# Weight ternarization moved out of a stage of its own and into the attention and first-FFN stages

### What does this kernel compute?

```python
def weight_quant(w):
    scale = 1.0 / jnp.clip(jnp.mean(jnp.abs(w)), 1e-05)
    return jnp.clip(jnp.round(w * scale), -1.0, 1.0) / scale
def bitlinear158(x, w, b):
    xq = act_quant(rms_norm(x))          # 8-bit activations, scale per token
    return jnp.einsum('bsd,od->bso', xq, weight_quant(w)) + b

xn = layernorm(x)                         # 2048 tokens x 2048
q, k, v = rope(xn @ Wq), rope(xn @ Wk), xn @ Wv
s = softmax(causal(q @ k.T / sqrt(128))) @ v @ W_out
h = gelu(silu(bitlinear158(xn, w1, b1)))  # w1: 8192 x 2048
g = silu(bitlinear158(layer_norm(h), w2, b2))   # w2: 2048 x 8192
out = x + s * g
```

### What does the change do?

Stage W is gone. A function builds the same work for one matrix as a list of small pieces: a zeroing, a first load, one piece for each chunk's sum, one for the thresholds, another first load, one piece for each chunk's comparison and store; each chunk's piece also issues the next chunk's load. For w1 the list has 36 pieces, and the attention stage emits one after each of its 64 units (four pairs of key/value heads for each of 16 query tiles). For w2 it has 132, and F1 emits one after every second of its 256 units; what is left follows after the loop. The thresholds are no longer made with matmuls: the 128 partial sums are folded to 32 by two DMAs and two adds, gathered into one row through HBM, and the three results are written to HBM, doubled seven times there and loaded to all partitions, thirteen DMAs for each matrix, each waiting for the one before. The comparison writes its first result into the output buffer in place of a separate one.

```diff
-    b.phase = "W"
...
+    def make_w_thunks(wi, w_h, nch, F, nelem, wch, ternb):
...
+        def t_load(c):
+            buf = wch[c % 2]
+            b.wait("sync", st["ch_free"][c % 2])
+            st["loads"][c] = b.dma("sync", buf[:, 0:F],
+                                   w_h[c * 128:(c + 1) * 128, :])
+
+        def t_stat(c):
+            buf = wch[c % 2]
+            b.waits("vector", [st["loads"][c], st["z"]])
...
+                v.tensor_reduce(wacc[:, 2 + wi:3 + wi], buf[:, 0:F], AX.X,
+                                ALU.add, apply_absolute_value=True)
...
+            thunks.append(lambda c=c: (t_load(c + 1) if c + 1 < nch
+                                       else None, t_stat(c)))
+
+        def t_scales():
...
+            while n > 32:
+                h = n // 2
+                b.wait("gpsimd", prev)
+                ev_d = b.dma("gpsimd", wacc[0:h, col + 1:col + 2],
+                             wacc[h:n, col:col + 1])
+                b.waits("vector", [ev_d])
...
+            b.wait("gpsimd", ev_g1)
+            ev_g = b.dma("gpsimd", srow[0:1, SB:SB + 32], wfold_sc[wi, :])
+            b.wait("vector", ev_g)
...
+            while n < 128:
+                b.wait("gpsimd", prev)
+                prev = b.dma("gpsimd", wrep_sc[wi, n:2 * n, :],
+                             wrep_sc[wi, 0:n, :])
+                n *= 2
+            b.wait("gpsimd", prev)
+            prev = b.dma("gpsimd", wsc[:, 3 * wi:3 * wi + 3],
+                         wrep_sc[wi, :, :])
...
+        def t_tern(c):
+            buf = wch[c % 2]
+            tb = ternb[c % 2]
+            b.waits("vector", [st["loads"][c], st["wsc_done"],
+                               st["tern_free"][c % 2]])
...
+            st["ch_free"][c % 2] = ev_t
+            b.wait("gpsimd", ev_t)
...
+            st["tern_free"][c % 2] = b.dma("gpsimd", dst, src)
...
+                if w1_th:
+                    w1_th.pop(0)()
             q_free[qt % 2] = last_smm
+        while w1_th:
+            w1_th.pop(0)()
...
                 ui += 1
+                if w2_th and ui % 2 == 0:
+                    w2_th.pop(0)()
             w_free[ob % 2] = last_mm
+        while w2_th:
+            w2_th.pop(0)()
         b.barrier()
```

More of the change, by code:

```diff
@@ L143, in build_nc @@
     w1t_sc = scr("w1t_sc", [NOB, ND, 128, 512], BF16)
+    wfold_sc = nc.dram_tensor("wfold_sc", [2, 32], F32, kind="Internal").ap()
+    wrep_sc = nc.dram_tensor("wrep_sc", [2, 128, 3], F32,
+                             kind="Internal").ap()
     w2t_sc = scr("w2t_sc", [ND, NOC, 128, 128], BF16)
@@ L175, in build_nc @@
     b2cols = e(nc.sbuf_tensor("b2cols", [128, ND], F32))
+    srow = e(nc.sbuf_tensor("srow_w", [1, 96], F32))
+    wacc = e(nc.sbuf_tensor("wacc", [128, 8], F32))
     b.dma("sync", tri2[:], tri_h[:, :])
@@ L361, in build_nc @@
         pA_ps.close()
-    b.phase = "W"
[L364 to L390, removed]
-                    v.drain()
[L392 to L406, removed]
@@ new lines, in make_w_thunks, with t_zero, statw, fold @@
+    def make_w_thunks(wi, w_h, nch, F, nelem, wch, ternb):
+        st = {"ch_free": [None, None], "tern_free": [None, None],
+              "z": None, "wsc_done": None}
+        thunks = []
+        SB = 48 * wi
+        def t_zero():
+            st["z"] = b.do("vector", lambda v, wi=wi: v.memset(
+                wacc[:, wi:wi + 1], 0.0), mark="dv")
+        thunks.append(t_zero)
+        st["loads"] = {}
+        def t_load(c):
[6 more added lines that the diff above has]
+            b.waits("vector", [st["loads"][c], st["z"]])
+            def statw(v, buf=buf):
+                v.drain()
+                v.tensor_reduce(wacc[:, 2 + wi:3 + wi], buf[:, 0:F], AX.X,
+                                ALU.add, apply_absolute_value=True)
+                v.drain()
+                return v.tensor_add(wacc[:, wi:wi + 1], wacc[:, wi:wi + 1],
+                                    wacc[:, 2 + wi:3 + wi])
+            st["ch_free"][c % 2] = b.do("vector", statw, mark="dv")
+        for c in range(nch):
+            if c == 0:
+                thunks.append(lambda: t_load(0))
+            thunks.append(lambda c=c: (t_load(c + 1) if c + 1 < nch
+                                       else None, t_stat(c)))
+        def t_scales():
+            col = 4 + 2 * wi
+            b.wait("vector", st["ch_free"][(nch - 1) % 2])
+            prev = b.do("vector", lambda v: (
+                v.drain(),
+                v.tensor_copy(wacc[:, col:col + 1],
+                              wacc[:, wi:wi + 1]))[-1], mark="dv")
+            n = 128
+            while n > 32:
[4 more added lines that the diff above has]
+                b.waits("vector", [ev_d])
+                def fold(v, h=h, col=col):
+                    v.drain()
+                    return v.tensor_tensor(
+                        wacc[0:h, col:col + 1], wacc[0:h, col:col + 1],
+                        wacc[0:h, col + 1:col + 2], ALU.add)
+                prev = b.do("vector", fold, mark="dv")
+                n = h
+            b.wait("gpsimd", prev)
+            ev_g1 = b.dma("gpsimd", wfold_sc[wi, :],
+                          wacc[0:32, col:col + 1])
+            b.wait("gpsimd", ev_g1)
+            ev_g = b.dma("gpsimd", srow[0:1, SB:SB + 32], wfold_sc[wi, :])
+            b.wait("vector", ev_g)
+            def scals(v, nelem=nelem):
@@ L407, in scals @@
                 v.drain()
-                v.tensor_scalar_max(srow[0:1, 4 * wi + 3:4 * wi + 4],
-                                    srow[0:1, 4 * wi:4 * wi + 1], EPS)
+                v.reduce_sum(srow[0:1, SB + 32:SB + 33],
+                             srow[0:1, SB:SB + 32], AX.X)
                 v.drain()
-                v.tensor_scalar_mul(srow[0:1, 4 * wi + 1:4 * wi + 2],
-                                    srow[0:1, 4 * wi + 3:4 * wi + 4], 0.5)
-                return v.tensor_scalar_mul(
-                    srow[0:1, 4 * wi + 2:4 * wi + 3],
-                    srow[0:1, 4 * wi + 3:4 * wi + 4], -0.5)
@@ L416, in build_nc @@
[L416 to L456, removed]
@@ new lines, in scals @@
+                v.tensor_scalar_mul(srow[0:1, SB + 33:SB + 34],
+                                    srow[0:1, SB + 32:SB + 33], 1.0 / nelem)
+                v.drain()
+                v.tensor_scalar_max(srow[0:1, SB + 36:SB + 37],
+                                    srow[0:1, SB + 33:SB + 34], EPS)
+                v.drain()
+                v.tensor_scalar_mul(srow[0:1, SB + 34:SB + 35],
+                                    srow[0:1, SB + 36:SB + 37], 0.5)
+                v.drain()
+                return v.tensor_scalar_mul(
+                    srow[0:1, SB + 35:SB + 36],
+                    srow[0:1, SB + 36:SB + 37], -0.5)
@@ new lines, in t_scales @@
+            prev = b.do("vector", scals, mark="dv")
+            b.wait("gpsimd", prev)
+            prev = b.dma("gpsimd", wrep_sc[wi, 0:1, :],
+                         srow[0:1, SB + 34:SB + 37])
+            n = 1
+            while n < 128:
+                b.wait("gpsimd", prev)
+                prev = b.dma("gpsimd", wrep_sc[wi, n:2 * n, :],
+                             wrep_sc[wi, 0:n, :])
+                n *= 2
+            b.wait("gpsimd", prev)
+            prev = b.dma("gpsimd", wsc[:, 3 * wi:3 * wi + 3],
+                         wrep_sc[wi, :, :])
@@ L457, in build_nc @@
+            st["wsc_done"] = prev
             if wi == 0:
-                ev_c1 = b.do("vector", lambda v: (
+                b.waits("vector", [prev])
+                b.do("vector", lambda v: (
                     v.drain(),
[L460 to L464, removed]
@@ L465, in build_nc, with ternf @@
-        b.barrier()
-        pw.close()
-        pw_ps.close()
+                    v.tensor_scalar(c1c[:], m1c[:], wsc[:, 2:3],
+                                    1.0 / 127.0, ALU.mult,
+                                    ALU.mult))[-1], mark="dv")
+        thunks.append(t_scales)
+        def t_tern(c):
[3 more added lines that the diff above has]
+                               st["tern_free"][c % 2]])
+            def ternf(v, buf=buf, tb=tb, wi=wi):
+                v.drain()
+                v.tensor_single_scalar(tb[:, 0:F], buf[:, 0:F],
+                                       wsc[:, 3 * wi + 1:3 * wi + 2],
+                                       ALU.is_lt)
+                v.drain()
+                return v.scalar_tensor_tensor(
+                    tb[:, 0:F], buf[:, 0:F],
+                    wsc[:, 3 * wi:3 * wi + 1], tb[:, 0:F],
+                    ALU.is_gt, ALU.subtract)
+            ev_t = b.do("vector", ternf, mark="dv")
+            st["ch_free"][c % 2] = ev_t
+            b.wait("gpsimd", ev_t)
+            if wi == 0:
+                dst = w1t_sc[:, c, :, :].rearrange("ob d o -> d ob o")
+                src = tb[:, 0:F].rearrange("d (ob o) -> d ob o", ob=NOB)
+            else:
+                dst = w2t_sc[:, c, :, :].rearrange("dpc o dp -> o dpc dp")
```

(28 more changed lines are left out.)

### What does the profiler show before the change?

The page is one execution under the profiler, slowest core; times in us unless marked ns, Lnnn a source line. Parts: engine busy times, 40 slices in busy tenths (PEclk is TensorE's granted clock), DMA queues, the critical chain, the costliest instruction groups (busy, mean ns, idle before and its releaser), DMA issues.

```text
span 8615.4 us, 50715 instructions; the slowest of 8 cores (8506.1 to 8615.4 us)
## 1 busy us (share of the span) xinstructions
PE 4229.4 (49%) x18355; PEld 1836.1 (21%) x18696; DVE 2407.3 (28%) x2453; ACT 1612.4 (19%) x1427; POOL 1002.5 (12%) x564
## 2 busy tenths in 40 slices
PE   1100000065566567777899957950100102966967
PEld 0100000022222222222344423410000001422423
DVE  5565565413344311100122210012322322011011
ACT  1100000001100245556211121013333331000000
POOL 0001001100000000000011100004344342000000
PEclk9999999987788778888899988965555555987877
DMA  2198878802211100000333343111221222465454
GB/s 79 56 331 261 250 259 241 238 19 64 71 63 61 52 31 28 21 21 14 108 116 116 115 160 102 57 52 59 62 84 59 61 86 78 144 185 169 134 159 127
DMA packets 379517, 945.65 MB, mean 110 GB/s; under 512 B 49028, under 2 KB 278532, under 8 KB 346244
## 3 DMA queue, kind: packets, MB, share of 16 engines
q1 hardware_dynamic: 315528, 707.47, 26.1%
q0 software_dynamic: 63744, 234.91, 8.1%
HBM read 707.44 MB, written 234.88 MB: 109 GB/s over the span
## 4 chain that ended last, share of the span: by engine, by line
PE 46%; DMA 18%; DVE 14%; ACT 8%; issue 3%; POOLq 3%; POOL 3%; ACTq 1%; DVEq 1%; SPq 1%
PE pM L1236 11%; PE pF L843 10%; PE pO L917 5%; DMA wstg<-wkvq 3%; POOLq L1042 3%; POOL ab L1043 3%; DMA w2t_sc<-tern 3%; PE pA L626 3%; PE pB L626 3%; DMA w1t_sc<-tern 2%; DMA wch<-w2T 2%; DMA w2b<-w2t_sc 2%; DVE tern L442 2%; PE pAV L736 2%; DMA wch<-w1T 2%
## 5 line engine op out<-in xcount | busy, mean ns | idle before, releaser
L1236 PE MATMUL pM<-x2q,w2b 128*128 128x512 bf16 x4008 | 971.4, 405 | 58.8 <-DMA w2b<-w2t_sc 52.9
L843 PE MATMUL pF<-w1b,xq1b 128*128 128x512 bf16 x4014 | 881.5, 379 | 7.3 <-DMA w1b<-w1t_sc 2.8
L1098 PE MATMUL pT<-identb,xqt 128*128 128x128 bf16 x1024 | 127.6, 296 | 1363.3 <-DVE xqt L1084 1335.0
L726 ACT ACTIVATE Pp<-pS 128x1024 bf16<-128x1024 f32 x544 | 550.9, 1023 | 622.1 <-PE pS L711 370.9
L1236 PEld LDWEIGHTS pM<-x2q,w2b 128*128 128x128 bf16 x4096 | 418.0, 103 | 586.5 <-issue 313.3
L917 PE MATMUL pO<-woutb,abuf 128*128 128x512 bf16 x2007 | 441.4, 380 | 134.3 <-DMA abuf<-at_sc 132.1
L843 PEld LDWEIGHTS pF<-w1b,xq1b 128*128 128x128 bf16 x4096 | 401.1, 98 | 488.8 <-issue 7.0
L399 PE MATMUL pW<-onecol,wacc 128*1 128x1 f32 x4 | 0.4, 163 | 859.4 <-DVE wacc L395 859.4
L626 PE MATMUL pA<-xn_fm,wres 128*128 128x512 bf16 x1004 | 233.9, 390 | 313.3 <-ACT wres L609 312.3
L1098 PEld LDWEIGHTS pT<-identb,xqt 128*128 128x128 bf16 x1024 | 88.3, 126 | 1404.0 <-issue 1395.5
L854 DVE SCALAR_TENSOR_TENSOR htmp<-pF,c1c,b1bc 128x512 f32<-128x512 f32 x256 | 192.2, 751 | 696.7 <-PE pF L843 625.5
(11 more groups left out here) (167 smaller groups left out, 5307.8 us busy)
## 6 DMA issues: line engine op xcount, KB each, us to landing
wch<-w1T SPq DMA_DIRECT2D x32, 4096.0 KB
wch<-w2T SPq DMA_DIRECT2D x128, 1024.0 KB
h_sc<-hsil POOLq DMA_DIRECT2D x256, 256.0 KB, 2.4
hbF<-h_sc SPq DMA_DIRECT2D x16, 4096.0 KB
wstg<-wkvq SPq DMA_DIRECT2D x96, 512.0 KB
w1t_sc<-tern POOLq DMA_DIRECT2D x16, 2048.0 KB, 28.6
w2t_sc<-tern POOLq DMA_DIRECT2D x64, 512.0 KB, 8.0
w1b<-w1t_sc SPq DMA_DIRECT2D x16, 2048.0 KB
```

The costliest lines, as they stand in the source:

```text
L726: ev_e = b.do("scalar", lambda s, par=par: s.activation(Pp[par][:], pS[par][:], AF.Exp, scale=SC_ATT), mark="ac")
L843: ins = t.matmul(ps[:], xq1b[:, dc * T + qt * 128: dc * T + (qt + 1) * 128], wb_[:, dc * 512:(dc + 1) * 512], start=(dc == 0), stop=(dc == ...
L1236: ins = t.matmul(ps[:], wb2_[:, oc * 128:(oc + 1) * 128], x2q[:, oc * 512:(oc + 1) * 512], start=(oc == 0), stop=(oc == NOC - 1))
```

### How long did it take before?

| what | value |
| --- | --- |
| time, median of 2 runs | 8893.22 us (8889.46 to 8896.98) |
| the profiled execution's own time | 8616.97 us |
| its span (core 4, the slowest) | 8615.4 us |
| spans of the eight cores | 8506.1 to 8615.4 us |
| TensorE matmul busy | 4229.4 us, 49% |
| VectorE busy | 2407.3 us, 28% |
| ScalarE busy | 1612.4 us, 19% |
| GpSimd busy | 1002.5 us, 12% |
| HBM read and written | 707.44 MB and 234.88 MB |

### Faster or slower?

Faster: a run takes 7.2% less time than it did.

The changed kernel takes 8092.28 us, the median of 13 runs (7917.57 to 8278.55), beside 8801.47 us for the kernel before (10 runs, 8547.08 to 8919.06). The ratio is 0.9277, with a 95% interval of 0.921 to 0.9344.

What follows compares the result with a forecast made beforehand. Stage W was taken as bound by DMA and VectorE, TensorE idle, all on the path. The sum was 8893 - 1270 (W) + 270 (attention) + 275 (F1) = about 8170 us, range 7950 to 8420.

Steps and rivals of the forecast that it cites:

- What stage W cost: Stage W, ahead of the next stage's first cast: ScalarE waits 1316.2 us, some 45 us of it own loads; about 1270 us removed.
- What attention pays: Attention, 64 units in 1261 us: grows by about 270 us from sums, comparisons, thresholds and query loads.
- The sums: Attention, w1 sum pieces of 13.1 us per chunk among short early units: 16 x 5 = 80 us.
- The comparisons: Attention, w1 comparison pieces of 23 us per chunk, 9.8 us of it store wait: 16 x 7 = 110 us.
- The queries: Attention: query loads now queue behind 4 MB chunks, 35 us.
- The thresholds: Attention: thirteen chained DMAs at 2.4 us of landing plus issue, 45 us; F1: another 45 us.
- The reason given: Attention: VectorE works in order, so the mask of the next unit waits behind the piece.
- What F1 pays: F1: grows by about 275 us from w1b loads, thresholds, last pieces and shared DMA bandwidth.
- The strongest term: F1: next w1b load stands behind waiting chunk loads in the sync queue, loses its prefetch; 15 x 10 = 150 us.
- the last pieces: Counted in F1's growth: the last weight pieces add 20 us.
- shared bandwidth: F1: shared DMA bandwidth in the second half adds 60 us.
- The strongest other side: Attention and F1: pieces stall TensorE, clock drops, W absorbed; near 9000 us; chances 0.05 within 2%, 0.02 slower.

### Why was the prediction right?

It forecast 8170 us, in 7950 to 8420, by taking 1270 us away from 8893 us and giving 545 us back. The measured time is 8092.28 us, ratio 0.9277. The main cause is that the weight work, which stood alone on the path for some 1265 us, now runs under attention and F1: ScalarE's first cast after it starts at 432 us in place of 1698 us. With the same pieces emitted one after the other ahead of each of the two stages, the kernel took 8642.72 us, where the kernel before took 8585.14 and 8591.55 us, attention fell back to 1284 to 1287 us and F1 to 886 us. So all of the gain is overlap, and none is cheaper work. As a ratio the forecast is 0.919, just outside the measured interval (0.921 to 0.9344): the saving was put about an eighth too high, since on core 4 some 603 us came back in the stages where 545 were forecast.

**What stage W cost: right.** 1270 us was the forecast, 1266 us the measurement. ScalarE's idle time ahead of the next stage's first cast was the right row for it, since it spans the stage whatever bound it.

**What attention pays: the sum right, its terms wrong, so that the sum is partly luck.** 270 us was the forecast; attention went from 1269 to 1539 and 1549 us. The ends of the 64 instructions that write its outputs (tile atile), one for each unit, show on core 4 that all of it lies in the units with pieces (us):

| units | pieces | before | after | TensorE's waits for queries, after |
| --- | --- | --- | --- | --- |
| 1 to 19 | sums | 223 | 325 | 60 |
| 20 and 21 | thresholds | 32 | 66 | 0 |
| 22 to 37 | comparisons | 304 | 447 | 112 |
| 38 to 64 | none | 710 | 710 | 0 |

- The sums were put at 80 us, 5 us each. Their stretch grew by 102 us, of which 60 us are waits for queries, so some 42 us are left for them. The short units, put at 7 to 14 us, took 8.7 to 13.6 us before the change in the first sixteen; the mask rows named for it do not show this.
- The comparisons were put at 110 us, from 23 us each, with 9.8 us of waiting for the store copied from stage W. That wait did not come along: 13.9 us for all sixteen, where they stood 28 us apart on average, more than those 23 us. Their stretch grew by 143 us, of which 112 us are waits for queries, so some 31 us are left for them. A duration moves with its instruction; a wait belongs to the place.
- The queries were put at 35 us. TensorE waited 192 us for them, 20 us of it ahead of attention's first matmul, but loading them one tile earlier shortened attention by some 60 us only: the wait behind the mask grew from 244 to 322 us. A row of waits is an upper bound of what its removal can give.
- The thresholds were put at 45 us. VectorE is held from 1939.97 to 1980.88 us, 41 us, of which TensorE feels 35.5 us.
- The reason given, that VectorE works in order and the mask stands behind a piece, was only part of it. With seven eighths of VectorE's w1 work left out, attention fell by about 85 us only, and TensorE still waited 179 us for queries; with all of the work kept but moved to the long units from query tile 6 on, it fell by some 170 us, to 1357 to 1389 us. The early units are short for the piece's VectorE time and for its traffic alike: up to 4 MB in and 2 MB out for each. That points to two limits, one behind the other: taking away one alone gave 60 or 85 us of the 270. A kernel without both at the early place was not run.

Two rows of core 4 after the change show the two halves of attention, with the pieces and behind them (busy us and instructions of PE, PEld, DVE, ACT and POOL, granted clock, DMA share, GB/s):

```profile
1614.00:2440.00 826.00, 347.56 (x1087) 111.64 (x1111) 437.27 (x146) 261.48 (x258) 101.72 (x64) 0.66 0.67 224
2440.00:3162.00 722.00, 552.84 (x2113) 198.20 (x2153) 72.15 (x57) 422.71 (x415) 20.51 (x28) 0.87 0.06 20
```

In the first 826 us TensorE is busy 42% of the time, in the rest 77%.

**What F1 pays: right in its main term, with one term missing.** 275 us was the forecast; 293 us in F1 and 30 us behind it were measured on core 4. The strongest term was the right one: the next w1b load stands in the sync queue behind chunk loads that wait for VectorE. It was put at 15 x 10 us and is 15 x 12.1 us, 181.7 us; with that load issued one block earlier F1 fell from about 1190 to 1021 to 1039 us. The Trainium skill, "DMA: Bandwidth & Descriptors", section "Anatomy of one DMA — SWDGE (gpsimd) path", says that any wait for a semaphore is done by the issuing sequencer before it hands over the transfer; the trace agrees, for the sync queue itself waited 538.4 us for sums and 579.7 us for comparisons in F1 (us in total, times, longest):

```profile
SPq L50 <- DVE tern L486: 579.7, 59, 48.3
SPq L50 <- DVE wacc L396: 538.4, 64, 35.4
```

The thresholds were put at 45 us and cost TensorE 10.5 + 14.4 = 25 us; the last pieces were put at 20 us and cost 30 us. Missing was the granted clock: F1's matmuls took 931.8 us in place of 881.5, at a mean of 0.90 in place of 1.00 over F1. In these rows of core 4 after the change it is at 1.00, the 2.4 GHz level, throughout one stretch and in the next, in which TensorE waited 9.6 us for w1b, at a mean of 0.90, so partly at the 1.2 GHz level:

```profile
3300.00:3350.00 50.00, 48.00 (x219) 21.70 (x222) 29.10 (x30) 9.44 (x15) 7.59 (x14) 1.00 0.66 224
3350.00:3400.00 50.00, 41.99 (x179) 18.47 (x183) 22.20 (x23) 6.39 (x11) 5.96 (x11) 0.90 0.58 208
```

With w1b's 182 us and 62 us behind VectorE (the thresholds' 25 us among them), its 50 us account for F1's 293 us. So the 60 us put down to shared bandwidth have no row of their own; the clock's 50 us and the other 37 us behind VectorE stand in their place.

**The strongest other side: not so.** Pieces that stall TensorE until the stages absorb all of W would have given about 9000 us. The stages took back about half, 603 of 1266 us. The granted clock did fall, from 0.82 to 0.76 over attention and from 1.00 to 0.90 over F1, but TensorE's busy time grew by only 15.7 us in attention (884.7 to 900.4) and 50 us in F1.

### What carries over to other kernels?

Work that stands in a stage of its own can be hidden under stages whose engines have room, and its price is then set by where each piece is put: put it where the unit around it is longer than the piece and its transfers; here that was worth some 170 us of attention. In a queue that works in order, issue the load that the bottleneck needs ahead of the pieces' loads that wait for another engine; for w1b that alone was worth some 160 us. Carry durations over from the old stage, but work out its waits anew, and take a long wait in the profile for a bound until its removal is measured.

### What was not expected of the hardware?

A query load of 1 MB that was issued at 2062.68 us beside chunk loads and stores reached TensorE only at 2103.10 us, 40 us later; the first query load of the kernel before held TensorE for 15.8 us. The Trainium skill, "DMA: Bandwidth & Descriptors", section "Issuing engines are not separate DMA queues", says that transfers started by ScalarE, SyncE or GpSimd interleave on the same 16 DMA engines; the trace agrees, with loads of the sync queue and stores of GpSimd's issued within 22 us and a DMA share of 0.99 in that stretch (2050 to 2100 us, 290 GB/s).

The thirteen chained small DMAs of the thresholds took about 41 us with the VectorE steps between them, some 3 us each, and while GpSimd's queue issued them in F1 the stores of h_sc stood behind: VectorE there waited 22.1 us for one of these. Here is VectorE's timeline of it in attention (start, us, instruction, idle time before it and what ended it):

```profile
1939.97 0.15 DVE L410 COPY wacc<-wacc 128x1 f32<-128x1 f32 x1
1948.67 0.15 DVE L422 TENSOR_TENSOR wacc<-wacc 64x1 f32<-64x1 f32 x1 [8.54 <-DMA wacc<-wacc]
1951.72 0.15 DVE L422 TENSOR_TENSOR wacc<-wacc 32x1 f32<-32x1 f32 x1 [2.91 <-DMA wacc<-wacc]
1959.44 0.17 DVE L436 TENSOR_REDUCE srow_w<-srow_w 1x1 f32<-1x32 f32 x1 [7.57 <-DMA srow_w<-wfold_sc]
...
1980.88 0.23 DVE L469 TENSOR_SCALAR c1c<-m1c,wsc 128x16 f32<-128x16 f32 x1 [20.39 <-DMA wsc<-wrep_sc]
```

The nine DMAs from the first write of the results to the load on all partitions are its longest wait, 20.39 us.
